# The expert stages' gate and up products on 128 + 64 input dimensions instead of 96 + 96

## The chip, the cores and the metric

The kernel runs on one core of a Trainium2 chip. Each core has engines with their own instruction streams: TensorE (PE in the rows; PEld are its weight loads), VectorE (DVE), ScalarE (ACT), GpSimd (POOL) and SyncE (SP), which issues DMAs. They wait for each other by semaphores alone. SBUF and PSUM have 128 partitions; TensorE takes both operands from SBUF, contracts over their partitions, and writes to PSUM. The metric is the device time of one execution in microseconds, of the same program in a few runs.

## The reference, cut to what matters

The program is a four-layer tower on 64 images of 36 tokens (2304 tokens, 192 features, fp32). The change touches two places in its last layer, both mixtures of experts. Cut to them:

```python
# L3_attn (after its mamba part): 8 experts, 2 per token
weights = jax.nn.softmax(topk_vals, axis=-1)
he = rms_x[:, None, :] * g_exp                      # g_exp: one scale per expert and feature
a = jnp.einsum('ned,edf->nef', he, w1)              # 192 -> 768
b = jnp.einsum('ned,edf->nef', he, w3)              # 192 -> 768
ffn = jnp.einsum('nef,efd->ned', jax.nn.silu(a) * b, w2)
# L3_ffn: 128 experts, 6 per token, at most 192 tokens an expert
gu = jnp.einsum('ech,ehf->ecf', xb, W_gate_up)      # 192 -> 2 x 464
g, u = jnp.split(gu, 2, axis=-1)
inter = jax.nn.silu(g) * u
yb = jnp.einsum('eci,eih->ech', inter, W_down) * w_buf.reshape(E, CAP, 1)
```

## The kernel before, in words

`program` strings some 35 blocks together, each with its own streams for the engines and a barrier at its end (`finish`). Two of them are `expert_block` (lines 2493 to 2653): "experts3" with 8 experts and a hidden size of 768 in 6 chunks of 128, and "experts4" with 128 experts and 464 in 4 chunks of 116. An earlier block has sorted the tokens by expert into a table of steps; a step is one expert with up to 192 tokens (TILE). A loop runs over trips of two steps, j = 0 and 1, each with buffers of its own; the table gives the number of trips.

The features are held as two parts of 96. For a step, SyncE loads the token numbers (line 2524), gate and up weights (2532, one DMA each), with "experts3" the expert's scale (2535), and the down weights (2542). GpSimd gathers the tokens' rows (2554). TensorE turns them by four transposes into PSUM (2571), and ScalarE copies them to `x` in two activations, one per part (2614), which in "experts3" multiply by the scale. Then, for each chunk, TensorE makes gate and up from two matmuls each (2583): 96 rows, 192 streamed tokens, both into one PSUM bank, of which four are used in turn. ScalarE takes silu of gate (2624), VectorE multiplies by up (2650). The down products follow (2594), ScalarE copies y out of PSUM (2631) and issues its store (2634).

TensorE's order in a trip is written out: transposes of both steps, gate and up of both, down of both. ScalarE's is: x of both, all silus, y of both. A chunk's products wait until the bank's last product by VectorE is done (`hidden`, four chunks earlier). SyncE's loads for a step wait until the buffer's last reader is through: `up` for gate and up weights, `down` for the down weights.

Other blocks that the rows show: `mlp_block`, whose second product (lines 387 and 390) ends an accumulation over 128 rows with one matmul over 24 rows; `softmax_attention_block`, whose line 869 writes the logits of two images to PSUM partitions 0 to 35 and 64 to 99; and the retention block, whose line 1544 has 96-column weights and streams 72 columns.

## Time and profile before

| what | value |
|---|---|
| runs | 3627.4, 3628.75, 3631.44 us; median 3628.75 |
| the profiled execution | span 3635.9 us (the page gives no other time of it) |
| busy share of the span | TensorE 72%, its weight loads 50%, VectorE 47%, ScalarE 27%, GpSimd 18% |
| HBM traffic over the span | 49 GB/s |
| mean granted TensorE clock | 0.819 of full |

Busy shares are means over blocks with different limits, so they don't say what an expert stage waits for. A fp32 matmul is two records in the trace, with a weight load each; their ends are modelled, so that the distance between starts tells the pace, and the busy time of a record doesn't. The views used are the groups by line, the busy time by windows, and the order in time of one engine.

### The profile page before, as it was taken

To read this page: it belongs to the slowest core of one execution; us is meant where nothing else is said; L and a number is where in the kernel's file an instruction comes from. 1 tells how busy PE (TensorE), PEld (TensorE's weight loads), DVE (VectorE), ACT (ScalarE), POOL (GpSimd) and SP (SyncE) were. 2 spreads that over 40 slices of the span, in tenths; PEclk is the share of its full clock that TensorE was granted. 3 is DMA by queue.
4 is the path that set the end of the run, shared out by engine and by line. 5 is a ranking of instruction groups with operands and counts; after the bars stand their busy time and mean duration, and the time that the engine had idled before them with its cause. 6 is when DMAs were issued, how large, how long until landed. Compare 5 with 4: busy or idle time off the path is not lost. (4 is left out here: it accounts for less than half of the span.)

```text
span 3635.9 us, 43669 instructions
## 1 busy us (share of the span) xinstructions
PE 2617.7 (72%) x11238; PEld 1834.8 (50%) x11238; DVE 1699.3 (47%) x3302; ACT 994.1 (27%) x2186; POOL 651.7 (18%) x731
## 2 busy tenths in 40 slices
PE   7874888898899799697655555439999321779964
PEld 4642665653455466345333333329999111468832
DVE  2455443313899622207599999421111376111143
ACT  1242111134333322315644444212222110112201
POOL 0001000100000010000033333331110457012273
PEclk9776665697899899898799999659999655889986
DMA  4033000111000120000000000025554100035366
GB/s 169 39 123 108 0 0 0 46 45 68 0 0 0 33 72 6 17 0 8 4 1 0 0 0 0 13 68 157 146 151 122 45 23 9 0 99 146 108 65 61
DMA packets 81208, 177.49 MB, mean 49 GB/s; under 512 B 31507, under 2 KB 48610, under 8 KB 80802
## 3 DMA queue, kind: packets, MB, share of 16 engines
q1 hardware_dynamic: 60832, 147.86, 13.3%
q0 software_dynamic: 14720, 21.63, 4.7%
q10 hardware_dynamic: 5600, 7.38, 0.6%
q8 instruction: 21, 0.34, 0.0%
q14 instruction: 35, 0.29, 0.0%
HBM read 125.04 MB, written 51.77 MB: 49 GB/s over the span
## 5 line engine op out<-in xcount | busy, mean ns | idle before, releaser
L2583 PE MATMUL psum<-scratch,full 96*128 96x192 f32 (+1 forms) x2048 | 369.4, 346 | 39.3 <-ACT scratch L2614 39.3
L2583 PEld LDWEIGHTS psum<-scratch,full 96*128 96x128 f32 (+1 forms) x2048 | 362.0, 200 | 44.1 <-issue 43.7
L2650 DVE TENSOR_TENSOR scratch<-scratch,psum 128x192 f32<-128x192 f32 (+1 forms) x256 | 90.6, 354 | 540.5 <-ACT scratch L2624 540.5
L1972 POOL TENSOR_TENSOR scratch<-scratch 128x576 f32<-128x576 f32 x128 | 180.2, 1408 | 661.1 <-DVE scratch L2024 646.0
L2024 DVE TENSOR_TENSOR_SCAN scratch<-scratch 128x864 f32<-128x864 f32 x128 | 262.3, 2049 | 0.7
L1183 PE MATMUL psum<-scratch,weights 128*96 128x288 f32 x768 | 239.9, 437 | 20.3 <-DVE scratch L1249 20.3
L1925 PE MATMUL psum<-scratch,identity 128*128 128x288 f32 x768 | 216.4, 419 | 24.3 <-POOL scratch L1972 24.3
L1955 ACT ACTIVATE scratch<-full,rates 128x280 f32 x384 | 174.8, 518 | 124.2 <-DVE scratch L2024 121.6
L452 PE MATMUL psum<-full,weights 96*116 x384 | 137.7, 523 | 86.1 <-DVEq L480 44.6
L2554 POOL DMA_INDIRECT scratch<-rows,scratch x100 | 91.1, 911 | 589.6 <-DMA scratch<-tokens 551.8
L1925 PEld LDWEIGHTS psum<-scratch,identity 128*128 128x128 f32 x768 | 142.2, 197 | 64.5 <-issue 16.2
L2594 PE MATMUL psum<-full,scratch 128*96 128x192 f32 (+1 forms) x1024 | 170.5, 326 | 0.0
L2594 PEld LDWEIGHTS psum<-full,scratch 128*96 128x96 f32 (+1 forms) x1024 | 166.4, 163 | 0.0
L2375 POOL DMA_INDIRECT tokens<-scratch x144 | 153.6, 1067 | 62.4 <-issue 31.1
L1914 PE MATMUL psum<-coef,scratch 96*128 (+1 forms) x256 | 54.0, 299 | 153.1 <-POOL scratch L1972 144.5
L1183 PEld LDWEIGHTS psum<-scratch,weights 128*96 128x96 f32 x768 | 114.7, 168 | 97.5 <-DVE scratch L1249 41.5
L2624 ACT ACTIVATE scratch<-psum 128x192 f32<-128x192 f32 (+1 forms) x256 | 84.5, 330 | 285.7 <-PE psum L2583 285.7
L1213 ACT ACTIVATE scratch<-full,rates 128x280 f32 x192 | 101.3, 528 | 192.6 <-DVE scratch L1243 189.1
L452 PEld LDWEIGHTS psum<-full,weights 96*116 96x116 f32 x384 | 74.4, 195 | 148.0 <-issue 57.7
L1243 DVE TENSOR_TENSOR_SCAN scratch<-scratch 128x288 f32<-128x288 f32 x192 | 143.7, 748 | 1.5 <-DVE scratch L1235 1.5
L2015 DVE TENSOR_TENSOR scratch<-scratch,psum 128x864 f32<-128x864 f32 x128 | 131.3, 1026 | 8.5 <-PE psum L1914 8.5
L1914 PEld LDWEIGHTS psum<-coef,scratch 96*128 96x128 bf16 x256 | 18.9, 100 | 205.2 <-DVE scratch L2033 190.1
(395 smaller groups left out, 4605.4 us busy)
## 6 DMA issues: line engine op xcount, KB each, us to landing
full<-a_w SPq DMA_DIRECT2D x84, 576.0 KB, 5.8
y<-zeros SPq DMA_DIRECT2D x30, 1152.0 KB, 6.9
full<-f_W SPq DMA_DIRECT2D x16, 576.0 KB, 4.0
full<-f_Wgate SPq DMA_DIRECT2D x22, 348.0 KB, 3.5
full<-f_Wup SPq DMA_DIRECT2D x22, 348.0 KB, 4.2
full<-f_Wdown SPq DMA_DIRECT2D x22, 348.0 KB
y<-scratch ACTq DMA_DIRECT2D x50, 144.0 KB, 4.3
scratch<-patches SPq DMA_DIRECT2D x8, 864.0 KB, 4.5
```

Of the source, the lines that this page charges most:

```text
L452: last = nc.tensor.matmul(up(j * chunks + k, q), w[:, c, k * chunk:k * chunk + chunk], x[:, c, span(g, n)], start=c == 0, stop=c == 1)
L1183: last = nc.tensor.matmul(m.psum[0:P, 6 + c, 0:N], w["Wout"][:, q, c * P:c * P + P], s[f"y{q % 2}"], start=q == 0, stop=q == CH - 1)
L1213: nc.scalar.activation(bl(s[f"a{q % 2}"])[:, :, 1:L], bl(delta[:, part(q), span(i, N)])[:, :, 1:L], ACT.Exp, scale=rates[:, q:q + 1]).then ...
L1243: nc.vector.tensor_tensor_scan(s[f"h{q % 2}"], s[f"a{q % 2}"], s[f"b{q % 2}"], 0.0, ALU.mult, ALU.add).then_inc(S["scan"], 1)
L1925: last = nc.tensor.matmul(m.psum[:, 4 + c, 0:N], m.identity[:], s[f"y{q % 2}"][:, c, :], start=q == 0, stop=q == STATES - 1)
L1955: last = nc.scalar.activation(bl(s[f"a{q % 2}"][:, c, :])[:, :, 1:L], bl(dt[:, c, span(i, N)])[:, :, 1:L], ACT.Exp, scale=rates[:, c, q:q ...
L1972: nc.gpsimd.tensor_tensor(s[f"y{q % 2}"][:, OWN:C, :], s[f"h{q % 2}"][:, OWN:C, :], s[f"c{q % 2}"].broadcast_to([128, C - OWN, N]), ALU.mu ...
L2015: nc.vector.tensor_tensor(s[f"b{q % 2}"], s["dtx"], spread_of(q, 0, C), ALU.mult).then_inc(S["b"], 1)
L2024: nc.vector.tensor_tensor_scan(flat(s[f"h{q % 2}"]), flat(s[f"a{q % 2}"]), flat(s[f"b{q % 2}"]), 0.0, ALU.mult, ALU.add).then_inc(S["scan" ...
L2375: nc.gpsimd.indirect_dma_start(out=self.tokens, in_=s[f"token{j}"], in_offset=None, out_offset=bass.IndirectOffsetOnAxis(ap=s[f"slots{j}"] ...
L2583: last = nc.tensor.matmul(m.psum[0:chunk, (j * chunks + k) % 4, q * TILE:q * TILE + TILE], wt[:, c, k * chunk:k * chunk + chunk], s[f"x{j} ...
L2594: last = nc.tensor.matmul(m.psum[0:P, 6 + j, h * D:h * D + D], s[f"hidden{j}"][:, k, h * HALF:h * HALF + HALF], wb[f"wd{j}"][:, k, :], sta ...
```

## The change

The 192 features of a step are held as 128 and 64 instead of 96 and 96. The 64-row part of x is kept twice, in partitions 0 to 63 and 64 to 127. Gate and up weights come as one array of three parts: the first 128 rows of gate, those of up, and a third that has gate's last 64 rows in partitions 0 to 63 and up's in 64 to 127. Each product is then one matmul over 128 rows and one over 64; of the latter, gate's have their operands in the lower row half and up's in the upper. Two chunks are made together: gate in one PSUM bank, up in another, and silu and the product with up each take both chunks in one instruction. The waits count pairs of chunks. The copy to x is three activations; it waits for `up` instead of `down`, and without a scale no longer for the weights. The callers pass the joint weights, and "experts3" its scale in the same 128 + 64 layout.

```diff
@@ -2490,17 +2490,17 @@
     finish(nc, sems)
 
 
-def expert_block(nc, m, load, name, r, rows, tokens, y_rows, wg, wu, wd, chunk, chunks, scale=None):
-    E, TM = r.experts, r.steps
-    F = chunk * chunks
+def expert_block(nc, m, load, name, r, rows, tokens, y_rows, wgu, wd, chunk, chunks, scale=None):
+    E, TM, LONG = r.experts, r.steps, 128
+    REST, F, PAIRS = D - LONG, chunk * chunks, chunks // 2
     s = carve(m.scratch[:], {f"{k}{j}": v for j in range(2) for k, v in (
-        ("index", (P, (2,), U32)), ("gathered", (P, (2, D), F32)), ("x", (P, (2, TILE), F32)),
-        ("silu", (chunk, (TILE,), F32)), ("hidden", (chunk, (chunks, TILE), F32)), ("y", (P, (2, D), F32)),
-        ("scale", (P, (2,), F32)))})
+        ("index", (P, (2,), U32)), ("gathered", (P, (2, D), F32)), ("x", (128, (2, TILE), F32)),
+        ("silu", (chunk, (2, TILE), F32)), ("hidden", (chunk, (chunks, TILE), F32)), ("y", (P, (2, D), F32)),
+        ("scale", (128, (2,), F32)))})
     wb = carve(m.full[:, 4:10, :].rearrange("p a t -> p (a t)"), {f"{k}{j}": v for j in range(2) for k, v in (
-        ("wg", (P, (2, F), F32)), ("wu", (P, (2, F), F32)), ("wd", (chunk, (chunks, D), F32)))})
+        ("wgu", (128, (3, F), F32)), ("wd", (chunk, (chunks, D), F32)))})
     names = ("index0", "index1", "weights0", "weights1", "gathered0", "gathered1", "turned", "x", "up", "silu",
              "hidden", "down", "y", "stored0", "stored1", "down_weights0", "down_weights1", "pool_turn", "act_turn", "sp_turn")
     sems = signals(nc, name, *names)
@@ -2508,9 +2508,11 @@
     pair = lambda k: (S[k + "0"], S[k + "1"])
     s_index, s_weights, s_down_weights, s_gathered, s_stored = map(
         pair, ("index", "weights", "down_weights", "gathered", "stored"))
-    loads = 16 * (2 if scale is None else 3)
+    loads = 16 * (1 if scale is None else 2)
     trips = lambda eng: eng.value_load(r.table[0:1, 2 * TM:2 * TM + 1], min_val=1, max_val=TM // 2)
     first_slot = lambda eng, t: eng.value_load(r.table[0:1, bass.ds(t + TM, 1)], min_val=0, max_val=E * r.stride)
+    bank = lambda j, n, q: 2 * ((j * PAIRS + n) % 2) + q
+    two = lambda t: t.rearrange("p (a t) -> p a t", a=2)
     with nc.Block() as block:
         @block.sync
         def _(sp):
@@ -2526,11 +2528,10 @@
                 for j in range(2):
                     t = 2 * i + j
                     e = sp.value_load(r.table[0:1, bass.ds(t, 1)], min_val=0, max_val=E - 1)
-                    sp.wait_ge(S["up"], chunks * t + chunks)
+                    sp.wait_ge(S["up"], PAIRS * t + PAIRS)
                     own_wait(sp, S["sp_turn"])
-                    for k, src in ((wb[f"wg{j}"], wg), (wb[f"wu{j}"], wu)):
-                        sp.dma_start(k, src[bass.ds(e, 1)].rearrange("e p c f -> p (e c) f")
-                                     ).then_inc(s_weights[j], 16)
+                    sp.dma_start(wb[f"wgu{j}"], wgu[bass.ds(e, 1)].rearrange("e p c f -> p (e c) f")
+                                 ).then_inc(s_weights[j], 16)
                     if scale is not None:
                         sp.dma_start(s[f"scale{j}"], scale[bass.ds(e, 1)].rearrange("e p c -> p (e c)")
                                      ).then_inc(s_weights[j], 16)
@@ -2559,34 +2560,41 @@
         @block.tensor
         def _(pe):
             pe.sem_inc(S["down"], 2)
-            pe.sem_inc(S["up"], 2 * chunks)
+            pe.sem_inc(S["up"], 2 * PAIRS)
             pe.sem_inc(S["turned"], 2)
             with pe.Fori(0, trips(pe)) as i:
                 for j in range(2):
                     t = 2 * i + j
                     pe.wait_ge(s_gathered[j], 32 * i + 32)
                     pe.wait_ge(S["x"], t + 1)
-                    for c in range(2):
-                        for h in range(2):
-                            last = nc.tensor.transpose(m.psum[0:P, 4 + j, c * TILE + h * HALF:c * TILE + h * HALF + HALF],
-                                                       s[f"gathered{j}"][:, h, c * P:c * P + P],
-                                                       m.identity[0:P, 0:P])
+                    for h in range(2):
+                        g = s[f"gathered{j}"]
+                        nc.tensor.transpose(m.psum[:, 4 + j, h * HALF:h * HALF + HALF], g[:, h, 0:LONG],
+                                            m.identity[0:P, 0:P])
+                        last = nc.tensor.transpose(m.psum[0:REST, 4 + j, TILE + h * HALF:TILE + h * HALF + HALF],
+                                                   g[:, h, LONG:D], m.identity[0:P, 0:P])
                     last.then_inc(S["turned"], 1)
                 for j in range(2):
                     t = 2 * i + j
                     pe.wait_ge(S["x"], t + 3)
                     pe.wait_ge(s_weights[j], loads * i + loads)
-                    for k in range(chunks):
-                        pe.wait_ge(S["hidden"], chunks * t + k + 1)
-                        for q, wt in enumerate((wb[f"wg{j}"], wb[f"wu{j}"])):
-                            for c in range(2):
-                                last = nc.tensor.matmul(m.psum[0:chunk, (j * chunks + k) % 4, q * TILE:q * TILE + TILE],
-                                                        wt[:, c, k * chunk:k * chunk + chunk], s[f"x{j}"][:, c, :],
-                                                        start=c == 0, stop=c == 1)
+                    x, wt = s[f"x{j}"], wb[f"wgu{j}"]
+                    for n in range(PAIRS):
+                        pe.wait_ge(S["hidden"], PAIRS * t + n + 1)
+                        out = lambda q, a: m.psum[0:chunk, bank(j, n, q), a * TILE:a * TILE + TILE]
+                        cols = lambda a: bass.ds((2 * n + a) * chunk, chunk)
+                        for q in range(2):
+                            for a in range(2):
+                                nc.tensor.matmul(out(q, a), wt[:, q, cols(a)], x[:, 0, :], start=a == 0, stop=False)
+                        for a in range(2):
+                            for q in range(2):
+                                half = slice(q * REST, q * REST + REST)
+                                last = nc.tensor.matmul(out(q, a), wt[half, 2, cols(a)], x[half, 1, :],
+                                                        start=False, stop=a == 1)
                         last.then_inc(S["up"], 1)
                 for j in range(2):
                     t = 2 * i + j
-                    pe.wait_ge(S["hidden"], chunks * t + chunks + 4)
+                    pe.wait_ge(S["hidden"], PAIRS * t + PAIRS + 2)
                     pe.wait_ge(S["y"], t + 1)
                     pe.wait_ge(s_down_weights[j], 16 * i + 16)
                     for h in range(2):
@@ -2608,20 +2616,25 @@
                 for j in range(2):
                     t = 2 * i + j
                     act.wait_ge(S["turned"], t + 3)
-                    act.wait_ge(S["down"], t + 1)
-                    act.wait_ge(s_weights[j], loads * i + loads)
-                    for c in range(2):
-                        last = nc.scalar.activation(s[f"x{j}"][:, c, :], m.psum[0:P, 4 + j, c * TILE:c * TILE + TILE],
-                                                    ACT.Copy if scale is None else ACT.Identity,
-                                                    **({} if scale is None else {"scale": s[f"scale{j}"][:, c:c + 1]}))
+                    act.wait_ge(S["up"], PAIRS * t + PAIRS)
+                    if scale is not None:
+                        act.wait_ge(s_weights[j], loads * i + loads)
+                    for c, src, dst in ((0, slice(0, LONG), slice(0, LONG)), (1, slice(0, REST), slice(0, REST)),
+                                        (1, slice(0, REST), slice(REST, 2 * REST))):
+                        turned = m.psum[src, 4 + j, c * TILE:c * TILE + TILE]
+                        if scale is None:
+                            last = nc.scalar.activation(s[f"x{j}"][dst, c, :], turned, ACT.Copy)
+                        else:
+                            last = nc.scalar.activation(s[f"x{j}"][dst, c, :], turned, ACT.Identity,
+                                                        scale=s[f"scale{j}"][src, c:c + 1])
                     last.then_inc(S["x"], 1)
                 for j in range(2):
                     t = 2 * i + j
-                    for k in range(chunks):
-                        nth = j * chunks + k
-                        act.wait_ge(S["up"], chunks * t + k + 1 + 2 * chunks)
-                        act.wait_ge(S["hidden"], chunks * t + k + 3)
-                        nc.scalar.activation(s[f"silu{nth % 2}"], m.psum[0:chunk, nth % 4, 0:TILE], ACT.Silu
+                    for k in range(PAIRS):
+                        nth = j * PAIRS + k
+                        act.wait_ge(S["up"], PAIRS * t + k + 1 + 2 * PAIRS)
+                        act.wait_ge(S["hidden"], PAIRS * t + k + 1)
+                        nc.scalar.activation(s[f"silu{nth % 2}"], two(m.psum[0:chunk, bank(j, k, 0), 0:2 * TILE]), ACT.Silu
                                              ).then_inc(S["silu"], 1)
                 for j in range(2):
                     t = 2 * i + j
@@ -2639,16 +2652,16 @@
 
         @block.vector
         def _(dve):
-            dve.sem_inc(S["hidden"], 4)
+            dve.sem_inc(S["hidden"], 2)
             with dve.Fori(0, trips(dve)) as i:
                 for j in range(2):
                     t = 2 * i + j
                     dve.wait_ge(S["down"], t + 1)
-                    for k in range(chunks):
-                        nth = j * chunks + k
-                        dve.wait_ge(S["silu"], chunks * t + k + 1)
-                        nc.vector.tensor_tensor(s[f"hidden{j}"][:, k, :], s[f"silu{nth % 2}"],
-                                                m.psum[0:chunk, nth % 4, TILE:2 * TILE], ALU.mult
+                    for k in range(PAIRS):
+                        nth = j * PAIRS + k
+                        dve.wait_ge(S["silu"], PAIRS * t + k + 1)
+                        nc.vector.tensor_tensor(s[f"hidden{j}"][:, 2 * k:2 * k + 2, :], s[f"silu{nth % 2}"],
+                                                two(m.psum[0:chunk, bank(j, k, 1), 0:2 * TILE]), ALU.mult
                                                 ).then_inc(S["hidden"], 1)
     finish(nc, sems)
 
...
@@ -3033,11 +3046,18 @@
         o["a3_" + k] = rows(v[A + k], 3)
     o["a3_w_router"] = rows(v[A + "w_router"])
     per_expert = lambda x, k: f32(np.stack([rows(e, k) for e in x]))
-    o["a3_w1"], o["a3_w3"], o["a3_w2"] = per_expert(v[A + "w1"], 2), per_expert(v[A + "w3"], 2), per_expert(v[A + "w2"], 6)
-    o["a3_g_exp"] = f32(v[A + "g_exp"].reshape(E1, 2, P).transpose(0, 2, 1))
+
+    def gate_up(g, u):
+
+        rest = np.concatenate([g[:, 128:], u[:, 128:]], 1)
+        return f32(np.stack([g[:, 0:128], u[:, 0:128], rest], 2))
+
+    o["a3_w13"], o["a3_w2"] = gate_up(v[A + "w1"], v[A + "w3"]), per_expert(v[A + "w2"], 6)
+    g = v[A + "g_exp"]
+    o["a3_g_exp"] = f32(np.stack([g[:, 0:128], np.concatenate([g[:, 128:], g[:, 128:]], 1)], 2))
     A2 = "L3_ffn_"
     o["f3_Wg"], o["f3_e_bias"] = rows(v[A2 + "Wg"].T), f32(v[A2 + "e_bias"][None])
-    o["f3_Wgate"], o["f3_Wup"] = (per_expert(v[A2 + "W_gate_up"][:, :, k * F2:k * F2 + F2], 2) for k in range(2))
+    o["f3_Wgu"] = gate_up(v[A2 + "W_gate_up"][:, :, 0:F2], v[A2 + "W_gate_up"][:, :, F2:])
     o["f3_Wdown"] = per_expert(v[A2 + "W_down"], 4)
     o["f3_Wsg"], o["f3_Wsu"], o["f3_Wsd"] = rows(v[A2 + "Wsg"]), rows(v[A2 + "Wsu"]), rows(v[A2 + "Wsd"], 8)
     q = np.arange(128)
```

## Rows read from the trace of the kernel before

**Rows 1.** The page: busy time by engine; costliest group by line (busy, mean ns, idle before)

```profile
PE 2617.7 (72%) x11238; PEld 1834.8 (50%) x11238; DVE 1699.3 (47%) x3302; ACT 994.1 (27%) x2186; POOL 651.7 (18%) x731
...
L2583 PE MATMUL psum<-scratch,full 96*128 96x192 f32 (+1 forms) x2048 | 369.4, 346 | 39.3 <-ACT scratch L2614 39.3
```

**Rows 2.** Windows of both stages: us; PE, PEld, DVE, ACT, POOL busy; PEclk, DMA share

```profile
2432.00:2800.00 368.00, 341.65 (x2020) 338.31 (x2021) 56.29 (x159) 84.33 (x242) 47.32 (x52) 0.94 0.56 152
3224.00:3436.00 212.00, 194.74 (x1144) 191.43 (x1144) 31.16 (x88) 50.44 (x154) 36.43 (x40) 0.94 0.46 131
```

**Rows 3.** Order in time of TensorE in "experts3": start, us, what [idle before]

```profile
2462.93 0.83 PE L2571 MATMUL psum<-identity,scratch 96*96 96x96 f32 x8
2465.56 17.54 PE L2583 MATMUL psum<-scratch,full 96*128 96x192 f32 x96 [1.81 <-ACT scratch L2614]
2482.94 7.96 PE L2594 MATMUL psum<-full,scratch 128*96 128x192 f32 x48
2490.74 0.83 PE L2571 MATMUL psum<-identity,scratch 96*96 96x96 f32 x8
...
2521.16 15.86 PE L2583 MATMUL psum<-scratch,full 96*128 96x192 f32 x96 [1.79 <-ACT scratch L2614]
2536.86 0.33 PE L2594 MATMUL psum<-full,scratch 128*96 128x192 f32 x1
```

**Rows 4.** Order in time of TensorE in "experts4"

```profile
3266.57 10.65 PE L2583 MATMUL psum<-scratch,full 96*116 96x192 f32 x64 [1.61 <-ACT scratch L2614]
...
3284.68 12.33 PE L2583 MATMUL psum<-scratch,full 96*116 96x192 f32 x64 [1.59 <-ACT scratch L2614]
```

**Rows 5.** Windows: granted clock (PEclk) behind a hole, later, and around line 390

```profile
2466.50:2469.50 3.00, 3.00 (x11) 3.00 (x11) 0.35 (x1) 0.33 (x1) 0.65 (x1) 0.50 0.21 67
2470.00:2483.00 13.00, 13.00 (x82) 13.00 (x81) 3.53 (x10) 3.30 (x10) 2.73 (x3) 1.00 0.46 114
...
1545.00:1556.00 11.00, 11.00 (x35) 5.43 (x34) 0.61 (x1) 1.74 (x3) 0.00 (x0) 1.00 0.00 1
```

**Rows 6.** Order in time of TensorE in `mlp_block`, 384 columns

```profile
1545.81 2.10 PE L377 MATMUL psum<-full,weights 96*128 x6
1547.74 4.04 PE L387 MATMUL psum<-scratch,weights 128*96 128x384 f32 x12
1551.70 0.88 PE L390 MATMUL psum<-full,weights 24*96 x2
1552.52 4.11 PE L387 MATMUL psum<-scratch,weights 128*96 128x384 f32 x12
1556.56 0.88 PE L390 MATMUL psum<-full,weights 24*96 x2
```

**Rows 7.** Order in time, column parts: matmuls (PE), loads (PEld) of line 869

```profile
571.69 1.55 PE L860 MATMUL psum<-weights,scratch 96*108 96x192 f32 x8
573.17 0.94 PE L869 MATMUL psum<-scratch 96*36 96x216 f32 x8
...
573.17 0.52 PEld L869 LDWEIGHTS psum<-scratch 96*36 96x36 f32 x8 [0.24 <-DVE scratch L1003]
```

**Rows 8.** Order in time of TensorE, line 1544 and what follows it

```profile
1407.12 2.88 PE L1544 MATMUL psum<-scratch 72*96 72x72 f32 x32
1409.84 5.52 PE L1516 MATMUL psum<-full,weights 96*96 x22
```

**Rows 9.** Order in time of ScalarE around the hole, both stages

```profile
2463.13 0.49 ACT L2631 ACTIVATE scratch<-psum 96x384 f32<-96x384 f32 x1 [3.33 <-PE psum L2594]
...
2464.61 1.34 ACT L2614 ACTIVATE scratch<-psum,scratch 96x192 f32<-96x192 f32 x4 [1.00 <-PE psum L2571]
...
3265.89 0.98 ACT L2614 ACTIVATE scratch<-psum 96x192 f32<-96x192 f32 x4 [1.07 <-PE psum L2571]
```

**Rows 10.** Groups by line: 384 columns on VectorE (busy, mean ns)

```profile
L487 DVE TENSOR_TENSOR scratch<-scratch,psum 116x384 f32<-116x384 f32 x3 | 1.7, 554 | 6.1 <-ACT scratch L474 6.1
```

**Rows 11.** Order in time: SyncE's issue of gate and up weights

```profile
2447.73 0.79 SPq L2532 DMA_DIRECT2D full<-a_w  x2
```

8 lines of the change are left out of this document (4 added, 4 removed).

## The prediction

> **What bounds the kernel now.** I read the page first: TensorE is the busiest engine, and the costliest group of all is line 2583, the gate and up products of the expert stages [rows 1]. Then the windows of the two stages. "experts3" holds 14 trips of two steps with six chunks each, "experts4" 11 trips of two steps with four: 168 and 88 chunks (4 matmuls each, and so the 2048 records of rows 1). In both windows TensorE and its weight loads are busy for over 90% of the time, ScalarE for under 25% and VectorE for under 16% [rows 2]. Last, the order in time of TensorE: a trip is gate/up, down, transposes, and one hole of about 1.8 us, in which TensorE waits for ScalarE's copy of the turned tokens into x (line 2614) [rows 3, 4]. So a trip is a chain of TensorE work plus that copy, and what the change is worth is read there.
>
> A matmul in fp32 is two records. The down part shows their pace at the full clock: 48 records from 2482.94 to 2490.74 are 0.1625 us each [rows 3]. Gate/up of a trip is 96 records; 96 x 0.1625 = 15.6, and the trip at 2521.16 takes 15.70 [rows 3]. The others take 17.38: after the hole the granted clock is 0.50 of full (1.2 GHz), and then 1.00 (2.4 GHz) [rows 5]. Such a stretch costs 17.38 - 15.70 = 1.68 us. It comes in 9 of the 13 trips after the first in "experts3" and in 6 of 10 in "experts4", where the same two lengths, with the last record's tail, are 12.33 and 10.65 [rows 4].
>
> **The products, per pair of chunks.** Before: 8 matmuls, 16 records, 2.61 us. After: 4 matmuls of 128 rows (8 records, 1.30 us) and 4 of 64 rows, gate's in rows 0 to 63 and up's in rows 64 to 127. If the two halves run at once, the 64-row part takes four steps of 0.163, 0.65 us instead of the 1.30 that 8 records take one after another: 0.65 us less per pair, 128 pairs (84 and 44), 83 us.
>
> Does TensorE run two parts of the array at once on such code? No row of before has two row halves. The nearest is line 869, whose outputs lie in two column parts: 8 records of 216 columns. Paced as lines 377 and 390 are (0.322 for 384 columns, [rows 6]), they would last 8 x 0.181 = 1.45 us alone; they last 0.94 with the tail of the last [rows 7]. Four steps of 0.181 and that tail fit, eight don't, although the code issues two matmuls of one part before those of the other. I take full overlap.
>
> **The price of changing the part of the array.** Each pair goes from the whole array to halves and back. Rows 6 show such a change, from 128 rows to 24 and back, inside one accumulation. Six records of 384 columns start 0.322 apart (1545.81 to 1547.74). Twelve records of line 387 then take 3.96 until line 390 starts, 0.10 more than 12 x 0.322. The two of line 390 take 0.82, 0.17 more. The next twelve take 4.04, 0.18 more. So a change costs about 0.095 (the array runs empty) and then 0.08 (the first load is no longer hidden), 0.35 there and back. Line 860 before line 869 gives the same: 8 records take 1.48, which is 0.18 over 1.30 [rows 7]. The load of 0.08 is one of 96 columns: line 1544, with 96-column weights and only 72 streamed columns, is paced at 2.72 / 32 = 0.085 [rows 8]. For 128 columns I scale it to 0.107, for 116 to 0.098, as estimates. A pair then pays 2 x (0.095 + 0.107) = 0.40 in "experts3" and 0.39 in "experts4".
>
> Net per pair 0.652 - 0.404 = 0.25, and 0.27; 84 x 0.248 + 44 x 0.266 = 32.5 us gained. Bounds: without overlap the 0.40 is a plain loss, 51 us over 128 pairs; with overlap and a free change the gain is 83 us. I take the middle because rows 6 and 7 show both of its terms.
>
> The Trainium skill ("TensorEngine Tiling (Array Packing)", Theoretical Speedup) allows up to twofold for a contraction of at most 64 rows, and by that alone the sum would be the 83 us. The same page (Key Properties) says that changing the mode drains the engine, with no price; rows 6 have the price, and it takes half of the gain.
>
> **x.** The turned tokens are now copied three times per step (128 rows, 64 rows, and the 64 rows again below), not twice. In the hole ScalarE finishes y at 2463.62, issues its store, and copies x from 2464.61: four copies in 1.34 us, about 0.31 apart; in "experts4" four in 0.98, about 0.22 apart [rows 9]. TensorE waits for the copies of the first step alone, so the hole grows by one copy: 13 x 0.31 + 10 x 0.22 = 6.2 us (in the first trip of a stage the second step's gather ends later and hides it). The copies of the second step lie beside the first pair of products.
>
> Four of the eight transposes of a trip now have 64 columns. If they too change the array part, that is at most 8 x 0.18 = 1.4 us per trip. They start at 2462.93 [rows 3] and the copy at 2464.61: half of it (0.7) is due by then, and all 1.4 fit before x is ready at about 2465.9. I cost them at nothing.
>
> **The clock.** A hole 0.2 to 0.3 us longer may bring the low clock in more of the trips. 8 of 23 are spared now; I take two of them as lost, 2 x 1.68 = 3.4 us, between 0 and 8 x 1.68 = 13.4.
>
> **ScalarE and VectorE.** Silu and product are half as many and twice as wide: 0.49 for 384 columns on ScalarE, 0.55 on VectorE [rows 9, 10]. A pair of PSUM banks is written again two pairs later, so about 0.49 + 0.55 and two hand-overs must fit beside one pair of 2.36 us on TensorE. They do; the last pair of a trip has the first down part (3.9, 2.6 in "experts4") as cover. Without cover it would be 1.2 us per trip. Fewer instructions there gain nothing, as both engines idle.
>
> **The loads.** One DMA of 1152 KB takes the place of two of 576 KB: SyncE issues one fewer. It is issued as before when the step's products are done, at 2447.73 for the trip whose products start at 2465.56 [rows 11, 3]; about 18 us are cover. ScalarE's old wait for "down" comes behind its own y in program order anyway, so its replacement by "up" moves nothing.
>
> **Sum.** -32.5 + 6.2 + 3.4 = -22.9 us. The profile gives its span alone, 3635.9, which is 7 us over the median run; the saving is a difference of durations, so I take it from the median: 3628.75 - 22.9 = 3606.
>
> **Rivals.**
> - Loads of the two halves go one after another. Then the 64-row part is paced by 8 loads of 0.107 (0.098), 0.86 (0.78) us, not 0.65: 84 x 0.204 + 44 x 0.13 = 23 us back, and the time is 3629. For it: no row shows two wide loads at once. Against it: the eight loads of line 869 take 0.52 in all beside its matmuls, at a pace that two parts keep up; but they are of 36 columns and would fit one after another too [rows 7]. The Trainium skill ("TensorE: Matmul & The Clock Gate", Measured speedup vs the span model) gives 3.07 for four row parts, and at that share of the ideal the sum too would come out near no change; rows 7 show no such loss for two column parts.
> - The change is cheaper than rows 6 say, because the halves' loads are pulled ahead: only the draining is left, 0.19 per pair, and the gain is 59 us, or 83 with no draining either: 3579, or 3555. Against it: line 869's first load starts with its first matmul and not before [rows 7].
> - Slower: the row halves don't overlap, and up's records wait for gate's. Then 16 records stay 16 records, and every pair pays the change: 50.9 + 6.2 + 3.4 = 60.5, 3689. It decides as soon as the overlap hides fewer than 0.40 of the 0.65 us per pair. For it: no row has two row parts; against it line 869.
> - Slower: the emptier array brings a second low stretch in every trip, 25 x 1.68, and the eight spared trips fall too: 3606 - 3.4 + 42 + 13.4 = 3658. Against it: the clock of lines 387 and 390 was 1.00 with a change every 1 to 4 us [rows 5, 6].
>
> **Chances.** Forecast 0.55 (3592 to 3620 by itself); cheaper change 0.12; serial loads 0.15, spread over both sides of no change; no overlap 0.12; clock 0.06. The range takes in the cheaper change and the serial loads with their bounds, and leaves out "no overlap", most of the clock and the free change: 3565 to 3645. About 0.2% (7 us) can be told from no change: faster 0.70, same 0.11, slower 0.19.
>
> **What would show it.** In the profile of the changed kernel: line 2583's successors start in couples a few ns apart in the 64-row part, and a pair takes 2.36 us at the full clock, with about 0.2 us over the pace at each change. If a pair takes 2.6 the loads are serial, at 3.0 there is no overlap, at 2.15 or less the change is cheaper. The hole before the products grows from 1.79 to 2.1 us. The trips of "experts3" shrink from 26.1 and 27.8 by about 1.2 us; if other stages move, or the hole grows by more, the prediction is wrong.

## The result and the profile after

| | before | after |
|---|---|---|
| median of 4 runs | 3628.07 us (3626.86 to 3631.44) | 3586.71 us (3586.24 to 3588.83) |
| profiled execution: span, mean granted clock | 3635.9 us, 0.819 | 3584.5 us, 0.824 |

The medians differ by 41.4 us, which is 0.9886 of the time before; the ratio with its 95% interval is 0.9877 [0.986, 0.9894]. The forecast was 22.9 us faster, so the direction holds, and 18.5 us of the gain are not in its sum. Beside the experiments below the kernel before was run 15 times more and took 3622.71 to 3642.14 us, so the total of a single run tells little below some 10 us; the experiments are read by their trips.

**First, which blocks moved.** The two profiled spans differ by 51 us, ten more than the medians. The other ten lie in a block that the change doesn't touch, `softmax_attention_block`. Its windows before and after, from barrier to barrier (us; busy time of PE, PEld, DVE, ACT and POOL; PEclk, which is the granted clock as a share of full; DMA share; GB/s):

```profile
329.50:714.50 385.00, 335.94 (x1440) 235.99 (x1440) 156.14 (x353) 51.27 (x97) 14.04 (x16) 0.62 0.02 9
```

```profile
330.10:703.90 373.80, 324.74 (x1440) 230.54 (x1440) 155.93 (x353) 51.30 (x98) 14.05 (x16) 0.65 0.02 10
```

The same code took 11 us less, at a higher granted clock (0.65 for 0.62). In the other profiled runs it was at either time too, whatever the kernel (385 us for the whole block in five of the fourteen, 374 to 375 in nine), so it says nothing on the change. I leave it out, and compare the two stages by themselves, from the barrier ahead of each to the one behind it: "experts3" 401.6 to 379.7 us, "experts4" 232.3 to 214.3, together -39.9. The rest of the program is equal to 0.3 us in sum (its blocks one by one to 0.9).

**The groups after**, by line, with busy us and mean ns of one, then the idle time before them (they answer to [rows 1, 10]):

```profile
L2663 DVE TENSOR_TENSOR scratch<-scratch,psum 128x384 f32<-128x384 f32 (+1 forms) x128 | 71.0, 554 | 521.4 <-ACT scratch L2637 521.4
...
L2588 PE MATMUL psum<-scratch,full 128*128 128x192 f32 (+1 forms) x1024 | 210.4, 351 | 46.2 <-ACT scratch L2628 27.6
...
L2637 ACT ACTIVATE scratch<-psum 128x384 f32<-128x384 f32 (+1 forms) x128 | 62.8, 490 | 246.6 <-PE psum L2592 246.6
L2592 PE MATMUL psum<-scratch,full 64*128 64x192 f32 (+1 forms) x1024 | 124.8, 365 | 0.0
```

2048 records stayed 2048: 1024 over 128 rows, 1024 over 64. The 64-row ones (line 2592) never waited for a semaphore, and silu and product took the 0.49 and 0.55 that the prediction gave them. The one idle time is line 2588's, the hole: 27.6 us in 13 trips is 2.12 each, against 1.79 [rows 1].

**A trip after**, in the order in time of TensorE (start, us, what, idle before); first one of "experts3" at the full clock, then the beginning of one behind whose hole the clock fell:

```profile
2505.68 1.56 PE L2588 MATMUL psum<-scratch,full 128*128 128x192 f32 x8 [2.12 <-ACT scratch L2628]
2507.18 0.92 PE L2592 MATMUL psum<-scratch,full 64*128 64x192 f32 x8
2508.03 1.57 PE L2588 MATMUL psum<-scratch,full 128*128 128x192 f32 x8
2509.52 0.92 PE L2592 MATMUL psum<-scratch,full 64*128 64x192 f32 x8
...
2519.77 8.04 PE L2602 MATMUL psum<-full,scratch 128*96 128x192 f32 x48
```

```profile
2479.18 1.56 PE L2588 MATMUL psum<-scratch,full 128*128 128x192 f32 x8 [2.12 <-ACT scratch L2628]
2480.68 1.65 PE L2592 MATMUL psum<-scratch,full 64*128 64x192 f32 x8
2482.26 2.43 PE L2588 MATMUL psum<-scratch,full 128*128 128x192 f32 x8
2484.62 0.92 PE L2592 MATMUL psum<-scratch,full 64*128 64x192 f32 x8
```

A pair is 2508.03 - 2505.68 = 2.35 us. Its 64-row part goes from 2507.18 to 2508.03 although it is 8 records of a kind that, one after another, are paced at 0.163. In the second trip the 64-row part takes 1.58 to the next record, and the windows show why:

```profile
2480.90:2483.90 3.00, 3.00 (x13) 2.56 (x14) 0.56 (x1) 0.49 (x1) 1.67 (x2) 0.50 0.08 25
2485.00:2494.80 9.80, 9.80 (x72) 7.84 (x68) 2.22 (x4) 1.96 (x4) 1.17 (x2) 1.00 0.43 136
2505.70:2519.70 14.00, 14.00 (x96) 11.38 (x96) 2.77 (x5) 3.47 (x8) 3.64 (x4) 1.00 0.40 137
```

The granted clock is 0.50 (1.2 GHz) for some three microseconds, which begin here about 1.5 us behind the hole's end (2479.18; the first eight records still take 1.50), and 1.00 (2.4 GHz) after that; in the trip from 2505.70 it is 1.00 from the start. I call this a low stretch, and a trip that has one *hit*. A hit costs 1.59 us here (a trip of 26.50 against 24.91), 1.68 before.

**The ledger of the 39.9 us.** Trips are counted from first transpose to first transpose; "full" is a trip without a low stretch.

| | experts3 | experts4 | sum | forecast |
|---|---|---|---|---|
| full trip | 26.11 to 24.91, x13 | 18.11 to 17.27, x10 | -24.0 | -23.7 |
| trips hit | 9 to 8 of 13 | 6 to 1 of 10 | -10.9 | +3.4 |
| first trip | 30.48 to 27.95 | 19.83 to 19.21 | -3.2 | -2.6 |
| before the first transpose | 12.87 to 11.63 | 17.66 to 17.01 | -1.9 | 0 |

The change itself did what it was priced at. The term of the clock has the wrong sign and is 14.3 us off, of the 17.0 by which this sum misses the forecast. The counts are those of one profile on either side; how far they repeat is the first thing to test.

### The profile page after: what moved, and what is told of

It reads as the page before. It is cut to its first block and busy times, and to the rows that moved or that the text cites. A ratio compares the mean times of both kernels' runs of the same rounds, so it can differ in the third digit from the quotient of the medians.

```text
span 3584.5 us, 42818 instructions
## 1 busy us (share of the span) xinstructions
PE 2559.9 (71%) x11238; PEld 1722.9 (48%) x11238; DVE 1679.7 (47%) x3174; ACT 993.6 (28%) x2108; POOL 651.4 (18%) x731
## 5 line engine op out<-in xcount | busy, mean ns | idle before, releaser
L2663 DVE TENSOR_TENSOR scratch<-scratch,psum 128x384 f32<-128x384 f32 (+1 forms) x128 | 71.0, 554 | 521.4 <-ACT scratch L2637 521.4
L2588 PE MATMUL psum<-scratch,full 128*128 128x192 f32 (+1 forms) x1024 | 210.4, 351 | 46.2 <-ACT scratch L2628 27.6
L2588 PEld LDWEIGHTS psum<-scratch,full 128*128 128x128 f32 (+1 forms) x1024 | 170.9, 195 | 76.5 <-issue 76.5
L1183 PEld LDWEIGHTS psum<-scratch,weights 128*96 128x96 f32 x768 | 114.9, 169 | 97.4 <-DVE scratch L1249 41.4
L2637 ACT ACTIVATE scratch<-psum 128x384 f32<-128x384 f32 (+1 forms) x128 | 62.8, 490 | 246.6 <-PE psum L2592 246.6
L2592 PE MATMUL psum<-scratch,full 64*128 64x192 f32 (+1 forms) x1024 | 124.8, 365 | 0.0
```

Source lines behind the costliest of these rows:

```text
L1183: last = nc.tensor.matmul(m.psum[0:P, 6 + c, 0:N], w["Wout"][:, q, c * P:c * P + P], s[f"y{q % 2}"], start=q == 0, stop=q == CH - 1)
L2588: nc.tensor.matmul(out(q, a), wt[:, q, cols(a)], x[:, 0, :], start=a == 0, stop=False)
L2592: last = nc.tensor.matmul(out(q, a), wt[half, 2, cols(a)], x[half, 1, :], start=False, stop=a == 1)
```

## The experiments

The open question: why does a longer hole give *fewer* low stretches? There are four readings. *Chance*: the count varies from run to run. *Place*: the stages begin some 10 to 35 us earlier, and the clock is decided by when a hole comes. *Density*: the changed products keep the array busy in another way, and a hole ahead of them is taken otherwise. *Length*: the trips repeat, and the length of one sets where the next hole falls. Others tested the price of the halves and of the change.

The count of every run, from the order in time of TensorE; one sign for each trip after the first (H hit, . at the full clock, 2 or 4 hit by a low stretch two or four times as long, g behind a late gather), with the length of a full trip. Where no full trip came, as in "experts3" of longer_once and "experts4" of longer_trips, the length is that of the changed kernel and the added matmuls:

```
                 experts3                 experts4
before           HH.HH.HHH.HH.   26.11    H.HH.H.HH.  18.11
after            HH.H.H.H.HH.H   24.91    ...H......  17.27
after_again      .H.HH.H.H.HH.   24.91    .H........  17.27
late_short       HH.H.H.HH.H.H   24.91    ....H.....  17.27
late_long        HH.H.H.HH.H.H   24.91    ..H.......  17.27
pairs_only       HHH.HH.HH2HHH   26.11    .HH.H.H.H.  18.03
longer_once      HHHHHHHHHHHHH   25.74    H.H.H.HH.H  18.10
longer_trips     H.H.H.H.H.H.H   26.55    HHHHHHHHHH  18.9
before_longer    HHH.HH.HH.HHH   28.53    ..........  20.53
two_copies       H..H..H..H..H   24.50    ..........  16.95
one_half         HH4.2HH2.2HH2   28.77    2..H..H.H.  19.84
fewer_changes    .........H...   23.74    ...H..g...  16.53
filled_hole      .............   24.91    ..........  17.27
combined_filled  .............   23.32    ......g...  16.21
```

### after_again, late_short, late_long: chance and place

The changed kernel once more; and with "experts4" meant to begin later, by a fill of 600 or 1800 columns on VectorE for which SyncE's first load waits:

```diff
             load(sp)
+            if late:
+                sp.sem_inc(S["go"], 1)
+                sp.wait_ge(S["late"], 1)
...
+            if late:
+                dve.wait_ge(S["go"], 1)
+                nc.vector.memset(m.scratch[:, 8000:8600], 0.0).then_inc(S["late"], 1)
```

> The changed kernel once more, for the number of trips whose products start in a low-clock stretch (in the first profile 8 of 13 later trips of experts3 and 1 of 10 of experts4, 1.59 us each; before 9 and 6). Theory 'place': which trips are hit depends on when their hole falls, so the numbers may differ from the first profile by several, mainly in experts4, while every trip at the full clock takes 24.9 and 17.3 us again. Theory 'density': two row halves at work keep the clock up, so experts4 has 0 to 2 again. Time 3587 (+-3) by both, more by 1.6 per further stretch.

> The changed kernel with all of experts4 started later by one VectorE fill of 600 columns (about 0.6 to 1 us), nothing else. 'Place': the number of hit trips in experts4 moves away from 1, by several in at least one of the two late runs; time 3588 plus 1.6 per stretch gained. 'Density': it stays at 0 to 2 in both; time 3588. In both, full-clock trips 17.3 us.

> As the short delay, with a fill of 1800 columns (about 1.9 to 2.2 us). 'Place': another number of hit trips than in the short one, anywhere from 0 to 8; time 3589 plus 1.6 per stretch gained. 'Density': 0 to 2; time 3589.

Measured: 3585.47, 3586.92 and 3596.86 us; the last had its attention block at 385 us, which explains its 10. "experts3" has 7 or 8 hits and "experts4" 1 in all three, though not always in the same trips. The fills took 0.56 and 1.56 us, but their stages began to turn tokens 17.34 and 18.11 us behind the barrier, in the range of the kernels without a fill (16.85 to 18.18); the attention block's 10 us moved late_long more. With a trip of 17.27 us the count was 1 in all four profiles, so neither chance in the changed kernel nor these shifts explain 6 becoming 1. The kernel before has one profile. The nearest to a repeat is pairs_only below: 5 hits in "experts4", but 11 in "experts3", where before has 9 with the same 96-row products, hole and length. So a part of the counts does vary.

### filled_hole: is it the hole?

Eight matmuls of the identity go into the hole, to a PSUM bank that the next products overwrite:

```diff
                     last.then_inc(S["turned"], 1)
+                for f in range(8):
+                    nc.tensor.matmul(m.psum[:, 0, 0:128], m.identity[:], m.identity[:], start=True, stop=True)
                 for j in range(2):
```

> The changed kernel with eight idle-time matmuls (identity by identity, 128 columns, about 1.7 us at the full clock) between the transposes and the products, whose result is overwritten. If the hole is what brings the low clock, no trip starts in a low stretch any more: 9 x 1.59 = 14 us less, 3573, with trips of 24.9 and 17.3 throughout. Rival: the low stretch does not come from the hole; then 9 or so stay and the time is 3587, or up to 0.2 us per trip more (3592) where the matmuls end after x is ready.

The hole of a trip, in the order in time of TensorE, and the windows of all trips after the first of both stages (PEclk is the third from the end):

```profile
2462.90 1.98 PE L2578 MATMUL psum<-identity 128*128 128x128 f32 x16
2465.21 1.56 PE L2590 MATMUL psum<-scratch,full 128*128 128x192 f32 x8 [0.33 <-ACT scratch L2630]
2466.70 0.92 PE L2594 MATMUL psum<-scratch,full 64*128 64x192 f32 x8
```

```profile
2462.20:2788.10 325.90, 320.02 (x2186) 281.93 (x2184) 43.23 (x78) 81.02 (x183) 43.71 (x48) 1.00 0.49 156
3212.50:3385.00 172.50, 172.08 (x1201) 151.20 (x1199) 22.18 (x40) 46.62 (x120) 32.76 (x36) 1.00 0.45 148
```

No trip is hit, and a trip is as long as a full one without the fill (24.91, 17.27). So with the hole filled the low stretches are gone: the hole causes them. "experts3" is 369.4 us, 10.4 less than after. "experts4" gains nothing: one low stretch is saved, but in the first trip of a stage the eight fills run at the low clock and in the way (products begin 3.63 us after the last transpose, where it was 0.16). The time is 3587.21, 14 above what was expected: the attention block took its 385 us in this run, and the first trips of the two stages lost 3.8.

### longer_trips, longer_once, before_longer: density or length

Matmuls of 480 columns, whose result nobody reads, go between the products and the down part: two or one in the changed kernel, three in the one before. Products and hole stay what they are.

```diff
                         last.then_inc(S["up"], 1)
+                for f in range(2):
+                    nc.tensor.matmul(m.psum[:, 4, 0:480], m.identity[:], m.zeros[:, 0:480], start=True, stop=True)
                 for j in range(2):
```

> The changed kernel with two idle matmuls of 480 columns (0.81 us at the full clock) between the products and the down part of every trip: full-clock trips of 25.7 and 18.1 us, with hole and products as they are. Theory 'length': whether a hole brings the low clock depends on when it falls, and the length of the trip decides how that moves from one trip to the next; following the holes of the profiles so far, 18.1 gives 4 to 6 hit trips of 10 in experts4 (before had 6 of 10 at 18.11) and 25.7 gives 9 to 13 of 13 in experts3. Time 3587 + 25 x 0.81 + about 8 x 1.6 = 3620. 'Density': the hits stay at 1 and 7 to 8, the array being busier than it was; time 3607.

> The kernel before with three idle matmuls of 480 columns (1.21 us) between the products and the down part: full-clock trips of 27.3 and 19.3 us, nothing else changed. 'Length': 27.3 gives 0 or 1 hit trips of 13 in experts3 where 26.11 gave 9, and 19.3 gives 5 to 7 of 10 in experts4; so the longer kernel loses only 25 x 1.21 - 8.5 x 1.68 = 16 us. 'Density': 9 and 6 hits as before, 30 us longer. To be read from the trips in the profile, because the softmax block of this kernel differs by some 10 us between runs.

> The changed kernel with one idle matmul of 480 columns per trip, 0.82 us by the last runs (two took 1.64): full-clock trips of 25.7 and 18.1, the length that experts4 had before. 'Length': 9 to 13 hits of 13 and 4 to 6 of 10, time 3587 + 20 + 8 x 1.6 = 3620. 'Density': 7 to 8 and 1 as in the changed kernel, 3607; but the run with two matmuls had 10 of 10 in experts4, which it cannot explain.

One such matmul is two records and took 0.81 to 0.83 us, not the 0.40 with which the first two of these expectations reckon; so those trips were made longer than meant, their expected counts were for other lengths, and only longer_once has the length that was aimed at. Measured: 3642.96, 3672.45 and 3620.37 us. The windows of "experts4" from its second trip to its last, of before, after, longer_once, longer_trips, before_longer and two_copies in this order:

```profile
3244.30:3435.60 191.30, 175.32 (x1042) 172.49 (x1039) 28.32 (x80) 45.97 (x140) 32.78 (x36) 0.95 0.46 134
```

```profile
3209.80:3384.00 174.20, 155.57 (x1041) 134.21 (x1040) 22.17 (x40) 46.54 (x120) 32.79 (x36) 0.99 0.43 147
```

```profile
3229.30:3419.70 190.40, 171.82 (x1061) 143.53 (x1059) 22.17 (x40) 46.55 (x120) 32.74 (x36) 0.95 0.41 134
```

```profile
3235.50:3440.70 205.20, 186.52 (x1081) 153.20 (x1080) 22.18 (x40) 46.56 (x120) 32.76 (x36) 0.92 0.38 124
```

```profile
3265.40:3470.50 205.10, 189.11 (x1101) 173.71 (x1100) 28.34 (x80) 46.07 (x140) 32.77 (x36) 1.00 0.42 125
```

```profile
3197.80:3367.20 169.40, 154.60 (x1041) 133.27 (x1039) 22.17 (x40) 39.48 (x100) 32.77 (x36) 1.00 0.46 151
```

The third from the end is the clock. With the *changed* products and the changed hole, a trip of 18.10 us gives the 0.95 and the 6 of 10 that the kernel before has with its own products at 18.11; one of 18.9 gives 0.92 and 10 of 10. With the products and the hole of *before*, a trip of 20.53 gives 1.00 and none. So with products and hole unchanged the length of the trip moves the count, and not in one direction; density falls as the reason for 6 becoming 1. The hits also come in patterns: every second trip at 26.55, every third at 24.50, every one at 25.74. Length alone isn't shown to fix the count. With its hit a trip of longer_trips lasts 20.54 us, as long as one of before_longer (20.53), and the first has a low stretch behind all ten holes, the second behind none; what differs is the hole (1.86 and 1.60 us), the products and when the first hole falls, and no run takes these apart. The time of longer_once came out as expected. Longer trips alone would have put longer_trips at 3586.7 + 25 x 1.64 = 3628; the nine more hits of "experts4" bring it to its 3642.96.

The Trainium skill ("TensorE: Matmul & The Clock Gate", A second HAM failure mode: psum-queue depth-cycling) tells of a kernel whose clock swings between two levels because TensorE idles shortly, but often, between groups of matmuls. The trace agrees on that much (0.50 and 1.00 around holes of about 2 us); that the count depends on the repetition's length, only the runs here show.

### one_half: is it the two halves that overlap?

All four 64-row matmuls of a pair use rows 0 to 63; so this kernel takes up's last 64 rows from gate's weights.

```diff
-                                half = slice(q * REST, q * REST + REST)
+                                half = slice(0, REST)
```

> The changed kernel with all four 64-row matmuls of a pair in rows 0 to 63 (up's 64-row part is taken from gate's weights; same sizes). If the halves of the array work at once in the changed kernel, a pair takes 4 x 0.163 = 0.65 us more, 3.0 in all; 128 x 0.65 = 83 us, and with other low stretches (trips of 28.8 and 19.9) 3665 to 3680. If not, the pair stays at 2.35 and the time at 3587.

A pair at the full clock in the order in time, and TensorE's weight loads of its 64-row part; then the same loads in the changed kernel, the first of them, and the first matmul records:

```profile
2564.79 1.57 PE L2588 MATMUL psum<-scratch,full 128*128 128x192 f32 x8
2566.29 1.56 PE L2592 MATMUL psum<-scratch,full 64*128 64x192 f32 x8
2567.79 1.57 PE L2588 MATMUL psum<-scratch,full 128*128 128x192 f32 x8
```

```profile
2566.29 1.27 PEld L2592 LDWEIGHTS psum<-scratch,full 64*128 64x128 f32 x8 [0.23 <-issue]
```

```profile
2460.46 0.62 PEld L2592 LDWEIGHTS psum<-scratch,full 64*128 64x128 f32 x8 [0.23 <-issue]
...
2460.46 0.19 PEld L2592 LDWEIGHTS psum<-scratch,full 64*128 64x128 f32 x2 [0.23 <-issue]
...
2460.46 0.43 PE L2592 MATMUL psum<-scratch,full 64*128 64x192 f32 x2
```

A pair takes 3.00 us (2.35 with two halves). By whole trips the overlap is worth (17.95 - 14.09) / 6 = 0.64 us per pair: the whole of the 0.652 of the forecast. With two halves a couple starts together, as the prediction asked: two of the eight loads lie in the first 0.19 us, all eight in 0.62, not 1.27, and the first two matmul records in 0.43, which is the length of one. The time, 3701.91, is above the range expected: the attention block took its 385 us, and this kernel has more and longer low stretches. They begin behind a hole as in the other kernels, at most 1.4 us after the products start, but one lasts some 13.6 us and five some 6.8. The longest, in two windows from the end of the down part on:

```profile
2523.60:2527.10 3.50, 1.38 (x12) 1.17 (x11) 0.00 (x0) 2.29 (x6) 0.00 (x0) 1.00 0.58 165
2527.10:2540.70 13.60, 13.60 (x40) 11.41 (x39) 1.11 (x2) 1.46 (x4) 3.64 (x4) 0.50 0.13 38
```

TensorE has work all along in the second, and the products of this trip take 24.44 us instead of 17.95. In this kernel only half of the array works for half of the time; that this is why a stretch lasts longer isn't shown, and pairs_only has one of 6.8 us with 96 rows at work throughout.

The Trainium skill ("TensorEngine Tiling (Array Packing)", Key Properties) says that different parts load weights and multiply at the same time. This trace agrees, for two row halves and loads of 128 columns.

### fewer_changes: the price of changing the part

Every second pair of chunks begins with its halves, so that two pairs meet in their 64-row parts and the next two in their 128-row parts: six changes in a trip of "experts3" go, and four in one of "experts4".

```diff
+                        back = (j * PAIRS + n) % 2 == 1
...
+                        order = (halves, full) if back else (full, halves)
+                        order[0](True)
+                        order[1](False).then_inc(S["up"], 1)
```

> The changed kernel with every second pair of a trip starting with its 64-row matmuls, so that the array changes its parts 6 and 4 times per trip instead of 12 and 8. If a change costs 0.20 us as the prediction has it, full-clock trips shrink to 23.7 and 16.5, 128 x 0.20 = 25.6 us in all; by 'length' 1 to 3 hits in experts3 and 3 to 5 in experts4 (9 in all in the changed kernel), 3 to 8 us less or none: 3555 to 3562. Rival: the draining is hidden by what follows and costs less; then 3580 or so.

```profile
2462.74 1.56 PE L2591 MATMUL psum<-scratch,full 128*128 128x192 f32 x8 [2.14 <-ACT scratch L2639]
2464.23 1.57 PE L2599 MATMUL psum<-scratch,full 64*128 64x192 f32 x16
2465.73 2.87 PE L2591 MATMUL psum<-scratch,full 128*128 128x192 f32 x16
2468.53 1.57 PE L2599 MATMUL psum<-scratch,full 64*128 64x192 f32 x16
...
2475.73 7.96 PE L2613 MATMUL psum<-full,scratch 128*96 128x192 f32 x48
```

In this order in time, 16 full records take 2468.53 - 2465.73 = 2.80 to the next part: 16 x 0.1625 = 2.60 and one change of 0.20. A full trip is 23.74 and 16.53 us, 1.17 and 0.74 less than after: 0.195 and 0.185 for each change saved, against 0.20 in the forecast. The time is 3553.69 us (median of 4, 3552.12 to 3564.91), 0.9784 [0.976, 0.9807] of the kernel before: 33 us beyond the change. Of these, 23 are the changes (13 x 1.17 + 10 x 0.74), and the hits of "experts3" fell from 8 to 1 in the profiled run, another 11. In "experts4" 3 to 5 hits were expected from the trip's length and 1 came, with one more trip slow behind a late gather: counts can't yet be told ahead.

### pairs_only and two_copies: the other parts of the change

pairs_only keeps 96 and 96 features and takes only the two chunks per activation and product:

```diff
-                    for k in range(chunks):
-                        pe.wait_ge(S["hidden"], chunks * t + k + 1)
+                    for n in range(PAIRS):
+                        pe.wait_ge(S["hidden"], PAIRS * t + n + 1)
...
+                            for a in range(2):
+                                for c in range(2):
...
+                                                            wt[:, c, bass.ds((2 * n + a) * chunk, chunk)], s[f"x{j}"][:, c, :],
```

two_copies holds x as features 0 to 127 and 64 to 191, so that two copies of 128 rows do for three; gate and up take their 64-row parts from either end:

```diff
-                                half = slice(q * REST, q * REST + REST)
-                                last = nc.tensor.matmul(out(q, a), wt[half, 2, cols(a)], x[half, 1, :],
+                                half = slice((1 - q) * REST, (2 - q) * REST)
+                                last = nc.tensor.matmul(out(q, a), wt[half, 2, cols(a)], x[half, 1 - q, :],
...
-        rest = np.concatenate([g[:, 128:], u[:, 128:]], 1)
-        return f32(np.stack([g[:, 0:128], u[:, 0:128], rest], 2))
+        rest = np.concatenate([u[:, 0:64], g[:, 128:]], 1)
+        return f32(np.stack([g[:, 0:128], u[:, 64:], rest], 2))
```

> The kernel before (96 + 96 rows) with the pairs of chunks alone: gate of two chunks in one bank, up in another, silu and product 384 columns wide. If half as many and wider instructions on ScalarE and VectorE gain nothing, as the prediction has it, full-clock trips stay at 26.1 and 18.1 us with 8 to 10 and 5 to 7 trips hit by a low stretch, and the time is that of before, 3628 (some 10 more where the softmax block takes its longer time). Rival: a part of the gain comes from them; then trips are shorter by up to 0.5 us.

> The changed kernel with features 0 to 127 and 64 to 191 as the two parts of x, each one transpose wide and one copy: gate takes its 128 rows from the first part and its 64 from rows 64 to 127 of the second, up its 128 from the second and its 64 from rows 0 to 63 of the first, with weights and scale laid out for it. No row is copied twice. If the third copy is what made the hole longer (2.14 for 1.79 us in experts3), it is 1.8 and 1.6 again and full-clock trips 24.6 and 17.05, 6.2 us in all; hits by 'length' 4 to 6 and 0 to 1: 3574 to 3580. Rival: the hole is set by something else on ScalarE; then 3587.

A full trip of pairs_only, the window of its longest low stretch, and the hole of two_copies, all in "experts3":

```profile
2539.43 15.86 PE L2586 MATMUL psum<-scratch,full 96*128 96x192 f32 x96 [1.79 <-ACT scratch L2617]
2555.12 7.97 PE L2597 MATMUL psum<-full,scratch 128*96 128x192 f32 x48
```

```profile
2703.00:2709.80 6.80, 6.80 (x22) 6.80 (x23) 0.55 (x1) 0.73 (x2) 2.83 (x4) 0.50 0.27 85
```

```profile
2477.48 1.56 PE L2588 MATMUL psum<-scratch,full 128*128 128x192 f32 x8 [1.71 <-ACT scratch L2627]
```

pairs_only: 3627.57 us. In "experts3" products (15.69) and hole (1.79) are as before, and half as many activations buy nothing, as the prediction had it; in "experts4" the hole is 0.08 us shorter (1.60 to 1.51, a trip 18.11 to 18.03). 11 trips of "experts3" are hit, one of them by a stretch of double length, more than I expected. two_copies: 3568.02 us, better than the 3574 to 3580 expected. The hole is 0.41 us shorter (2.12 to 1.71), a full trip 0.41 and 0.32; that makes 8.5 of its 18.7 us, four hits fewer (5 and 0) make 6.4, and the rest lies outside these trips. Its hole in "experts3" is about that of before (1.79), and still the hits differ, 5 against 9.

### combined_filled: the best version

Fewer changes, two copies, and six fills after the first step's transposes, ahead of the second step's:

```diff
                     last.then_inc(S["turned"], 1)
+                    if j == 0:
+                        for f in range(6):
+                            nc.tensor.matmul(m.psum[:, 0, 0:128], m.identity[:], m.identity[:], start=True, stop=True)
```

> Fewer changes of the array's parts, two copies, and six idle matmuls (128 columns) behind the first step's transposes in every trip, so that TensorE works through most of the hole: full-clock trips of 23.4 and 16.3, no trip hit. 3554 (fewer changes) - 6 - 2 x 1.6 = 3545; up to 3555 if the gathers, which were late in two trips of experts4 with fewer changes, are late more often.

```profile
2445.77 1.53 PE L2579 MATMUL psum<-identity 128*128 128x128 f32 x12
2447.14 0.25 PE L2572 MATMUL psum<-identity,scratch 96*128 96x96 f32 x1
...
2447.98 1.56 PE L2594 MATMUL psum<-scratch,full 128*128 128x192 f32 x8 [0.35 <-ACT scratch L2641]
...
3272.91 0.30 PE L2572 MATMUL psum<-identity,scratch 96*128 96x96 f32 x1 [2.42 <-DMA scratch<-rows,scratch]
...
3273.30 2.56 PE L2594 MATMUL psum<-scratch,full 128*116 128x192 f32 x8
```

3538.35 us (median of 4, 3536.0 to 3553.58), 0.9759 [0.9728, 0.9789] of the kernel before, 48 us below the change and 7 below what was expected. Full trips are 23.32 and 16.21 us. The hole is at most 0.35, and no trip is hit but one: at 3272.91 the second step's transposes wait 2.42 us for a *gather*, and the products behind it are slow. The kernel before never waited there after a stage's first trip; that the gathers are late because trips are shorter is likely, but not tested.

## Why the prediction was right or wrong

- **The products: right.** A pair takes 2.35 us, forecast 2.36. one_half puts the overlap at 0.64 (forecast 0.652), fewer_changes the change at 0.185 to 0.20 (forecast 0.20). Both prices came from rows of other blocks [rows 6 to 8].
- **x: right in size.** The hole grew by 0.33 and 0.26, forecast 0.31 and 0.22. two_copies takes it back. In "experts4" two errors partly cancel: the third copy costs 0.32 (two_copies), more than forecast, and the pairs save 0.08.
- **The 64-column transposes, ScalarE, VectorE: right at nothing.** Eight transposes still start within 0.58 us; pairs_only shows the activations to be worth nothing in "experts3" and 0.08 us a trip in "experts4". The last change of a trip shows in the down part, whose first load is exposed (7.80 to 7.88, 5.20 to 5.28); the pair's price holds it already.
- **The clock: the step that failed.** "A hole 0.2 to 0.3 us longer may bring the low clock in more of the trips" took the hole's size for what decides. It forecast two low stretches more, +3.4 us; there were six fewer, -10.9. Of this 8.5 lie in "experts4"; the 9 to 8 of "experts3" is less than the counts vary. The bounds given with it, 0 and +13.4, leave out a gain without giving a reason for that. The rows had a hint: nine hits and four spared trips behind holes all of one size [rows 3, 4], which size can't explain. longer_once and before_longer show that a trip's length moves the count, with products and hole unchanged; the change shortened "experts4" from a length with 6 of 10 to one with 1, and the changed kernel brought back to that length (longer_once) has 6 again.
- **The loads: not seen.** The first trip and what lies ahead of it gained some 2.5 us more than the sum has. In "experts3" what lies ahead of the first transpose took 11.6 to 12.4 us in the kernels with one joint weight load and 12.9 to 13.1 in those with two, so fewer DMAs ahead of the first gather is a likely cause; it was not tested alone. In "experts4" it varies by more than the difference. The first trip runs in part at the low clock: its products in "experts3" took 18.52 before, 15.48 after and 16.41 in after_again, so its share is not the loads' alone.
- **Rivals.** Serial loads and no overlap are out (one_half), as is the cheaper change (fewer_changes). The clock rival erred in the sign: no trip after had a second low stretch.

Open: why a given length is lucky or not, which these runs don't settle (they give lengths with their counts, no rule), and why the attention block gets the lower clock in some runs.

## What to carry to other kernels

Price a change of the array's part, and an overlap of parts, from a place in the same trace where one occurs; here that gave a pair of chunks to 0.01 us, and it pays to order the work so that the part changes less often. Where a loop has a hole in front of its matmuls, don't forecast the clock from the hole's size: the count of low stretches can go either way as soon as anything changes the length of a trip, so put it in the range with both signs, or fill the hole. Compare block by block; a block that nobody touched moved by 11 us between two profiles.

## What was not expected of the hardware

- With unchanged products, 0.83 and 1.64 us more in a trip of 17.27 us took the trips at a low clock from 1 of 10 to 6 and 10; 2.4 us more in the kernel before took them from 6 to 0.
- A low stretch can last much longer than the usual three microseconds although TensorE has work all along: some 13.6 us in one_half, with its 64-row part in rows 0 to 63 alone, and 6.8 in pairs_only.
- At a distance of 20.53 or 20.54 us from hole to hole, one kernel had a low stretch behind every hole (longer_trips) and another behind none (before_longer).
- Two row halves gave the full factor of two on their part, weight loads of 128 columns included: 0.62 us of loads, not 1.27.
